# A decoder's last expert stage: routing by pieces between the units of one program

## The diff under test

The three programs ahead and the units become one program, unrolled. Every engine walks k from -22 over the 72 units (0 to 71), and routing is done for two groups (a pair, 1024 tokens) at a time, in pieces at fixed places ahead of the pair's first unit (18q): row statistics at -22 and -21, transposes at -16 and -13, logits at -13 and -10, exponent, logarithm and root at -9, -8 and -7, top two at -7 and -6. Only the first pair's pieces run before the units. Normalizing moves from VectorE to ScalarE. The top two are found by maxima, not by comparing all pairs of the 8 experts.

The `pC` matmul is gone. A pair's shares are transposed in f32, written to DRAM, and read back to all 128 partitions into `spread_share`, four transfers of two experts each for a group. The shares still reach the matmul of the biases, now one instead of two per sequence, at the end of a group. The result is added in two halves, and the last group's output is stored by two queues. TensorE waits for the first product's weights at unit 0 and for the second product's at its first second product (k = 2).

Cut to its core (removed code is in the listing above; the classes `Router`, `Shares` and the functions `choose_two` and `constants` go):

```diff
@@ moe_silu @@
+    PAIR = 2 * GB
+    UNITS = NG * N
+    PAIR_UNITS = 2 * N
+    FIRST = -22
+    SHARED_ROWS = 2 * 3 * E
+    CF = 64
+
+    def scheduled(k, at):
+        q, rest = divmod(k - at, PAIR_UNITS)
+        return q if rest == 0 and 0 <= q < NG // 2 else None
+
+    def later_for_first(k, at, first):
+        if k == first:
+            return 0
+        q = scheduled(k, at)
+        return q if q else None
...
+        pU = [c.ps(f"pU{i}", [P, GT]) for i in range(RING)]
+        pY = c.ps("pY", [P, GB, D])
+        turn = r.ps("turn", [P, DC, GT])
+        routes = r.ps("routes", [P, GT])
+        logits = routes[:, 0:PAIR * E].rearrange("p (b e) -> p b e", e=E)
+        share_turned = routes[0:PAIR * E, PAIR * E:PAIR * E + P]
+        cf_turned = routes[0:CF, GT // 2:GT].bitcast(f16)
...
+        eb, behind = c.sb("eb", [P, E]), c.sb("behind", [P, E])
+        spread_share = [c.sb(f"spread_share{i}", [P, E, GT]) for i in range(2)]
...
+                def keep_shares(q):
+                    sync.wait_ge(s["share_out"], q + 1)
+                    sync.dma_start(A["shares"][q], share_out[:, :]).then_inc(s["share_kept"], 16)
+                    sync.wait_ge(s["share_kept"], 16 * (q + 1))
+
+                def load_shares(g):
+                    if g >= 2:
+                        sync.wait_ge(hc_done, N * (g - 1))
+                    for n, landed in enumerate(spread_in[g % 2]):
+                        at = g % 2 * GB * E + n * PIECE * GB
+                        sync.dma_start(flat(spread_share[g % 2][:, n * PIECE:(n + 1) * PIECE, :]),
+                                       A["shares"][g // 2][at:at + PIECE * GB, :].rearrange("a t -> (a t)")
+                                       .partition_broadcast(P)).then_inc(landed, 16)
+
+                def store(g):
+                    sync.wait_ge(y_added, 2 * (g + 1))
+                    for at in range(HEAD_ROWS):
+                        store_rows(sync, at, g * GB, (g + 1) * GB)
+
+                for q in range(NG // 2):
+                    if q > 0:
+                        store(2 * q - 2)
+                    keep_shares(q)
+                    load_shares(2 * q)
+                    load_shares(2 * q + 1)
+                    if q > 0:
+                        store(2 * q - 1)
+                store(NG - 2)
+                sync.wait_ge(y_added, 2 * NG - 1)
+                for at in range(HEAD_ROWS):
+                    store_rows(sync, at, B - GB, B - GB // 2)
+                sync.wait_ge(stored, 16 * HEAD_ROWS * (NG + 1))
...
+                def invert(q):
+                    at = slice(q * PAIR, (q + 1) * PAIR)
+                    pool.wait_ge(s["ve"], q + 1)
+                    pool.tensor_tensor(rstd[:, at], ve[:, at], power[:, 0:PAIR], ALU.pow).then_inc(s["rstd"], 1)
...
+                def turn_shares(q):
+                    pe.wait_ge(s["share"], q + 1)
+                    pe.transpose(share_turned[:, :], share[:, :, :, :].rearrange("p a e b -> p (a e b)"), ident[:, :])\
+                      .then_inc(s["share_turned"], 1)
+
+                def turn_parts(g):
+                    pe.wait_ge(s["parts"], g // 2 + 1)
+                    pe.wait_ge(s["share_out"], g // 2 + 1)
+                    if g > 0:
+                        pe.wait_ge(s["cf"], g)
+                    for b in range(GB):
+                        last = pe.transpose(cf_turned[:, b * S:(b + 1) * S], parts[:, g % 2 * GB + b, :], ident16[:, :])
+                    last.then_inc(s["cf_turned"], 1)
+
+                def up(k):
+                    g, j = divmod(k, N)
+                    if k >= RING:
+                        pe.wait_ge(h_done, k - RING + 1)
+                    steps = [(dc, x, y) for dc in range(DC) for x, y in TERMS]
+                    for n, (dc, x, y) in enumerate(steps):
+                        last = pe.matmul(pU[k % RING][:, :], W1[x][:, j, dc, :],
+                                         (XH, XL)[y][:, dc, g * GT:(g + 1) * GT],
+                                         start=(n == 0), stop=(n == len(steps) - 1))
+                    last.then_inc(u_done, 1)
 
+                def down(k):
+                    g, j = divmod(k, N)
+                    pe.wait_ge(hl_done, k + 1)
+                    if j == N - 1:
+                        pe.wait_ge(s["cf"], g + 1)
+                    for b in range(GB):
+                        if j == 0 and g > 0 and b % 2 == 0:
+                            pe.wait_ge(y_added, 2 * g - 1 + b // 2)
+                        for n, (x, y) in enumerate(TERMS):
+                            last = pe.matmul(pY[:, b, :], (hh, hl)[x][k % RING][:, b * S:(b + 1) * S], W2[y][:, j, :],
+                                             start=(j == 0 and n == 0 and b % 2 == 0), stop=False, skip_group_check=True)
+                        if j == N - 1:
+                            at = (g * GB + b) * S
+                            last = pe.matmul(pY[:, b, :], cfT[:, at:at + S], b2_rows[0:CF, :], start=False, stop=False,
+                                             skip_group_check=True)
                     last.then_inc(down_done, 1)
 
-                def group(g, first):
-                    for j in range(N):
...
+                for k in range(FIRST, UNITS + 2):
+                    if k == 0:
+                        pe.wait_ge(split.low_done, 2)
+                    if 0 <= k < UNITS:
+                        up(k)
+                    q = later_for_first(k, -4, 2)
+                    if q is not None:
+                        turn_shares(q)
+                    for at, run in ((-16, lambda q: transpose(2 * q)),
+                                    (-13, lambda q: (weigh(2 * q), transpose(2 * q + 1))),
+                                    (-10, lambda q: weigh(2 * q + 1))):
+                        q = scheduled(k, at)
+                        if q is not None:
+                            if k < 0:
+                                pe.wait_ge(split.low_done, 1)
+                            run(q)
+                    for a in range(2):
+                        q = scheduled(k, 3 + a)
+                        if q is not None:
+                            turn_parts(2 * q + a)
+                    if k == 2:
+                        pe.wait_ge(split.low_done, 4)
+                        pe.wait_ge(s["b2_rows"], 1)
+                    if k >= 2:
+                        down(k - 2)
...
+                def norm(g, b0):
+                    act.wait_ge(s["shifted"], g // 2 + 1)
+                    if g >= 2:
+                        act.wait_ge(s["turned"], g - 1)
+                    for b in range(g * GB + b0, g * GB + b0 + 2):
+                        act.activation(rows[g % 2][:, b % GB, :], X[:, b, :], ACT.Identity, scale=rstd[:, b:b + 1],
+                                       bias=shift[:, b:b + 1]).then_inc(s["xn"], 1)
+
+                def rows_high(g):
+                    act.wait_ge(s["turned"], g + 1)
+                    act.activation(XH[:, :, g * GT:(g + 1) * GT], turn[:, :, :], ACT.Copy).then_inc(s["xh"], 1)
+
+                def exponent(q):
+                    act.wait_ge(s["ab"], q + 1)
+                    act.activation(ex[:, :, :], ab[:, :, :], ACT.Exp, scale=-1.0).then_inc(s["exp"], 1)
...
+                def take_shares(q):
+                    act.wait_ge(s["share_turned"], q + 1)
+                    if q > 0:
+                        act.wait_ge(s["share_kept"], 16 * q)
+                    act.activation(share_out[:, :], share_turned[:, :], ACT.Copy).then_inc(s["share_out"], 1)
+
+                def take_parts(g):
+                    act.wait_ge(s["cf_turned"], g + 1)
+                    act.activation(cfT[:, g * GT:(g + 1) * GT], cf_turned[:, :], ACT.Copy).then_inc(s["cf"], 1)
...
+                split.high(act)
+                act.activation(ident16[:, :], ident[:, :], ACT.Copy).then_inc(s["made"], 1)
+                act.wait_ge(s["tables_in"], 16 * TABLES)
+                for k in range(FIRST, UNITS + 1):
+                    if 0 <= k < UNITS:
+                        silu(k)
+                    if k >= 1:
+                        high(k - 1)
+                    for at, run in ((-18, lambda q: norm(2 * q, 0)), (-17, lambda q: norm(2 * q, 2)),
+                                    (-16, lambda q: rows_high(2 * q)),
+                                    (-15, lambda q: norm(2 * q + 1, 0)), (-14, lambda q: norm(2 * q + 1, 2)),
+                                    (-13, lambda q: rows_high(2 * q + 1)), (-9, exponent), (-8, logarithm), (-7, root),
+                                    (-4, take_shares), (3, lambda q: take_parts(2 * q)),
+                                    (4, lambda q: take_parts(2 * q + 1))):
+                        q = scheduled(k, at)
+                        if q is not None:
+                            run(q)
+                act.wait_ge(y_added, 2 * NG)
+                for at in range(HEAD_ROWS):
```

(200 more changed lines are left out.)

218 lines of the change are left out of this document (78 added, 140 removed).

## The computation

```python
h = layernorm(x)                                   # per token, over 256
shared = silu(h @ sW1 + sb1) @ sW2 + sb2           # 256 -> 128 -> 256
logits = einsum('btd,ed->bte', h, routing_W) + expert_bias       # 8 experts
activation = sqrt(softplus(logits))
top_vals, top_idx = top_k(activation, 2)
combine = sum(one_hot(top_idx, 8) * top_vals[..., None], axis=-2)
hdn = silu(einsum('nd,edh->enh', h, rW1) + rb1[:, None, :])      # every expert
y = einsum('enh,ehd->end', hdn, rW2) + rb2[:, None, :]
x = x + shared + einsum('ne,end->nd', combine, y)
```

## Baseline

| | |
|---|---|
| time, median of three | 1789.09 us |
| the profiled execution's own time | 1801.88 us |
| its span | 1800.2 us |
| last memset of the constants, start | 1485.60 us |
| last copy of the routing (`s_cfT`), start | 1571.29 us |
| first, last `s_pU` matmul, start | 1573.9, 1786.1 us |
| TensorE busy in 1500 to 1510 us, at granted clock 0.50 | 3.93 us, 16 matmuls |
| TensorE busy in 1540 to 1550 us, at granted clock 0.50 | 5.02 us, 189 matmuls |
| TensorE busy in 1640 to 1700 us, at granted clock 1.00 | 58.65 us of 60.00 |
| VectorE, ScalarE busy in 1640 to 1700 us | 27.71, 24.10 us |
| `a_pf`, a load of 512 KB, issue to landing | 4.0 us |
| whole span: TensorE, VectorE, ScalarE busy | 1308.9, 1085.2, 768.1 us |

### Its profile

The page is one execution under the profiler, slowest core; times in us unless marked ns, Lnnn a source line. Parts: engine busy times, 40 slices in busy tenths (PEclk is TensorE's granted clock), DMA queues, the critical chain, the costliest instruction groups (busy, mean ns, idle before and its releaser), DMA issues. The chain is left out here.

```text
span 1800.2 us, 33922 instructions
## 1 busy us (share of the span) xinstructions
PE 1308.9 (73%) x12427; PEld 1007.2 (56%) x12427; DVE 1085.2 (60%) x2003; ACT 768.1 (43%) x1302; POOL 740.7 (41%) x647
## 2 busy tenths in 40 slices
PE   3776737777874439999999538855788762299997
PEld 2555524666663428888888438622556542266665
DVE  4778744777764475555555492663788747644443
ACT  2455534566652513333333243231677761243443
POOL 1343336999983203444444232150677891000000
PEclk9877868888976559999999855556888865599999
DMA  4434376746630801222212260017633300000000
GB/s 176 131 120 130 113 175 127 120 95 124 101 48 16 361 9 54 62 63 62 60 61 61 101 232 1 2 33 120 137 69 61 61 2 0 1 13 19 16 23 24
DMA packets 96321, 143.49 MB, mean 80 GB/s; under 512 B 13108, under 2 KB 69558, under 8 KB 94136
## 3 DMA queue, kind: packets, MB, share of 16 engines
q1 hardware_dynamic: 87544, 116.95, 26.0%
q0 software_dynamic: 8640, 24.65, 4.4%
HBM read 85.56 MB, written 47.97 MB: 74 GB/s over the span
## 5 line engine op out<-in xcount | busy, mean ns | idle before, releaser
L2829 POOL TENSOR_TENSOR q_pl<-q_ex,q_ph 128x512 f16<-128x512 f32 x128 | 147.2, 1161 | 42.2 <-ACT q_ph L2790 41.5
L1776 POOL TENSOR_TENSOR r_siml<-r_sim,r_simh 128x512 f16<-128x512 f32 x128 | 146.0, 1162 | 15.3 <-ACT r_simh L1678 15.0
L1074 POOL DMA_INDIRECT expert_results<-mt_yout,m_deliver x78 | 77.4, 992 | 172.2 <-ACT mt_yout L1162 160.1
L2645 DVE TENSOR_REDUCE q_mx<-q_pS 128x4 f32<-128x512 f32 x128 | 86.6, 684 | 63.5 <-PE q_pS L2573 62.7
L1535 DVE TENSOR_TENSOR r_sim<-r_pS,r_causal 128x512 f32<-128x512 f32 x128 | 86.5, 681 | 54.2 <-PE r_pS L1449 50.4
L1107 PE MATMUL mt_pU<-mt_xh,m_w 128*128 128x256 f16 x624 | 116.2, 274 | 1.5 <-DVE mt_xl L1183 1.5
L1678 ACT ACTIVATE r_simh<-r_sim 128x512 f16<-128x512 f32 x128 | 80.0, 628 | 83.9 <-DVE r_sim L1535 79.7
L1107 PE MATMUL mt_pV<-mt_xh,m_w 128*128 128x256 f16 x624 | 115.4, 273 | 0.0
L1118 PE MATMUL mt_pY<-m_w,mt_hh 128*128 x624 | 106.4, 272 | 11.0 <-DVE mt_hl L1197 10.9
L3049 DVE TENSOR_TENSOR s_hc<-s_h,s_pC 128x512 f32<-128x512 f32 x64 | 44.0, 688 | 101.9 <-ACT s_h L3018 101.9
L1066 POOL DMA_INDIRECT mt_xin<-token_rows,m_fetch x78 | 76.0, 974 | 68.1 <-SPq L1058 44.6
(11 more groups left out here) (505 smaller groups left out, 4126.5 us busy)
## 6 DMA issues: line engine op xcount, KB each, us to landing
a_pf<-in_L_ffn_W SPq DMA_DIRECT2D x24, 512.0 KB, 4.0
m_w<-split_w SPq DMA_DIRECT2D x6, 2048.0 KB, 22.1
split_w<-a_ph SPq DMA_DIRECT2D x24, 256.0 KB, 2.0
split_w<-a_pl SPq DMA_DIRECT2D x24, 256.0 KB, 2.8
r_kstack<-k_bounce SPq DMA_DIRECT2D x48, 128.0 KB, 4.7
r_qstack<-q_bounce SPq DMA_DIRECT2D x48, 128.0 KB, 5.9
q_Q<-m_bounce SPq DMA_DIRECT2D x24, 256.0 KB, 6.1
X<-in_x SPq DMA_DIRECT2D x4, 1024.0 KB, 8.0
```

Of the source, the lines that this page charges most:

```text
L1074: pool.indirect_dma_start(results[:, :], bass.IndirectOffsetOnAxis(ap=deliver[:, at:at + 1], axis=0), yout[n % 2][:, a, :], None).then_inc ...
L1776: pool.tensor_tensor(siml[n % RING][:, :], sim[n % SIMS][:, :], simh[n % RING][:, :], ALU.subtract)\
L2645: dve.tensor_reduce(mx[:, at:at + UNIT], pS[n % 2][:, :, :], AX, ALU.max).then_inc(s["taken"], 1)
L2829: pool.tensor_tensor(pl[n % RING][:, :], ex[n % 3][:, :], ph[n % RING][:, :], ALU.subtract)\
```

## On the chip

New time over old: 0.9731, so faster.

The changed kernel takes 1742.63 us (median of four runs, 1740.78 to 1745.53) against 1788.86 us before; the ratio is 0.9731 with a 95% interval of 0.9708 to 0.9754. That is 46.2 us less. The time lies inside the forecast range, 13 us above the forecast time.

What follows compares the result with a forecast made beforehand. TensorE was taken to bound the units (busy 58.65 of 60 us), with serial routing ahead. About 60 us gained in front and about 7 us or less lost in the units were summed to about 59 us less: 1730 us, range 1713 to 1748.

Steps and rivals of the forecast that it cites:

- The front: Before the units: first weighted unit some 37 us after the start instead of 92, about 60 us gained.
- Norm, transposes, cuts and logits: Before the units: norm, transposes, high and low parts, logits of two groups one after the other, about 16 us.
- softplus and top two: Before the units: softplus and top two on 64 elements, with weight cuts between, 9 us.
- the shares' transpose, write and read back: Before the units, last stretch: transpose, write and read back of the shares, about 7 us.
- Four first products: Before the first weighted unit: four first products, about 6 us of TensorE work, already done by then.
- The matmul that spread the shares: In the units: without the 64 spreading matmuls, about 0.21 us apart at full clock, 14 us come back.
- The bias matmuls: In the units: half of the bias matmuls dropped gives 3 us back.
- Table loads: On ScalarE in the units: six loads of 1283 ns a pair, stalling TensorE 3 us a pair, some 10 us.
- the ring of three units: In the units: the ring of three swallows about 2 us of ScalarE's extra work from table loads.
- TensorE's share of the routing: In the units: transposes and logits of three pairs, some 4 us each at full clock, 12 us in all.
- The clock's restart: The clock's restart adds 2 us, counted with the units.
- reads of the shares too late for each group: Slower case: 2 MB broadcast reads over 35 us, not 23, hold every group over 12 us; over 1800 us in all.

## Looking back

### Why the prediction held, and where it missed

The forecast was 1730 us, with a range of 1713 to 1748 us; the changed kernel takes 1742.63 us, 46.2 us less than before. Which part of the kernel gains was forecast rightly; one term came out with the other sign, one wait had another holder, and the terms were added up wrongly.

**The main cause: the routing went from in front of the units to under them.** The routing of eight groups stood alone for 91.6 us, with TensorE busy for 24.6 us of it. Now the first product starts 17.9 us into the stage. With the changed kernel's own routing put back ahead of all units, and its instructions otherwise the same, the time was 1800.95 us, 10.8 us above the kernel before (1790.12 us beside it) and 58.3 us above the changed kernel's 1742.63 us. In its profile the front grew by 87.9 us, 29.3 us for each of the three further pairs, and what follows became only 25.0 us shorter, 8.3 us for each. So the hiding is worth about 58 us, and the cheaper top two, the norm on ScalarE and the missing matmul per unit don't add up to a gain on their own: with the routing in the open they end in a loss of 10.8 us.

**The front: about 60 us forecast, 57.1 measured, right in sum and in part by luck.** The first weighted unit was to start after 37 us and did so after 36.9 us (the stage begins at 1472.4 us, the multiplication by a share at 1509.3 us). Two terms of that sum missed by 3 us each and cancelled. Norm, transposes, cuts and logits took 12.8 us instead of 16 (1477.8 to 1490.5 us), and from the finished shares to the multiplication it took 9.9 us instead of 7 (1499.4 to 1509.3 us). Statistics and root with 5.4 us, and softplus and top two with 8.8 us, came near the 5 and 9 forecast. That last stretch was put down to the shares' transpose, write and read back. This was the wrong holder: in the chain of waits it is the second pair's statistics, root and norm. With these statistics moved into earlier gaps of VectorE, TensorE's idle stretch fell from 11.1 to 5.4 us and the stage became 3.4 us shorter. Only then did VectorE wait 3.88 us for the transfer, and the stretch took 7.1 us, as forecast for the transfer.

Four first products were to be done by then, and there were three: the program order puts the second pair's transposes and the first second product ahead of the fourth, and both had to wait. TensorE resumed at 38.4 us. 91.6 minus 38.4, plus 3.9 us for the three products, is 57.1.

**The matmul that spread the shares: 14 us back forecast, right.** Units follow one another in 2.60 us instead of 2.82 us, and 64 times 0.22 us is 14 us.

**The bias matmuls: 3 us back forecast, 3 us lost.** This is the term that failed in kind. Half as many are left, 32, but they have weights of 64 rows among neighbours of 128, and each lengthens the second product by 0.32 us (the 12 matmuls of one take 1.31 us, and with four bias matmuls among them 2.58 us). That is 10.2 us where 64 of 0.11 us took 7. With 128 rows instead, zero filled, the spacing around each fell from 0.42 to 0.22 us, the stage became 5.9 us shorter and the kernel took 1739.18 us, 3.5 us less. The Trainium skill, "TensorEngine Tiling (Array Packing)", section "Key Properties", says that changing the tiling mode drains TensorE; by that rule a 64-row matmul among full ones pays on both sides, and the trace agrees, with 0.1 us on each side at full clock. What made up for the loss is a wait that the forecast left out: TensorE waited 4.7 us for the additions of the result before and 1.4 us after, and the 1.4 us lie in the stretches with table loads, where they are counted below. The addition now comes in two halves; no run tried these halves by themselves.

**Table loads: 3 us a pair forecast, 2.4 us measured, right in kind and size.** In the three places where exponent, logarithm and root fall between units, a step took about 4.1 us (SiLU at 1535.19, 1539.28 and 1543.36 us) against 2.60 us, and TensorE lost 2.4 us in each place, 7.2 us in all; of the 4.4 us by which three such steps are longer, the ring of three units took up the other 2 us, as forecast. With copies in place of the functions in those pairs the holes closed and the kernel took 1735.36 us, 7.3 us less, with a stage 8.7 us shorter. Three pairs were put at some 10 us. The Trainium skill, "ScalarE activation tables: per-element evaluation and per-set limits", section "What a function is on this engine", puts functions of different sets one load of 1283 ns apart; the trace has the same 1283 ns.

**TensorE's share of the routing: 12 us forecast, about 14 us measured.** The forecast named transposes and logits, 4 us a pair. Eight transposes take 0.93 us and 24 logit matmuls 0.58 us at full clock, which is 3.0 us a pair, 9 us for three. The rest is what it didn't name: eight turns of the parts, 0.43 us each for four matmuls that are again 64 wide, the turns of the shares, and the lower clock at which the first eight transposes ran.

**The clock's restart: 2 us lost forecast, about 0.4 measured.** The forecast counted a new stretch at the lower clock and left out the old one. Before, the first twelve matmuls of the units took 4.28 us where they take 2.6 us at their later spacing of 0.216 us (mean granted clock 0.59 from 1574 to 1578 us), a loss of 1.7 us. After, TensorE ran 4.2 us at a granted clock of 0.50, a loss of 2.1 us.

**The addition of the terms was wrong.** 60 us gained in front and 7 us lost in the units make 53 us, or 1736 us; the forecast wrote 59 and 1730. The terms were better than their sum: the stage measured 57.1 gained, 5.5 lost, 0.4 lost at the end, together 51.2 us. For the units the terms above, with 4.7 us back from the additions, add up to 6 us lost, near the 5.5. So of the 13 us by which 1730 missed, 6 are this slip and about 2 the terms; the rest is the point below.

**What stays open: 5 us.** The stage is 51.2 us shorter between two profiled executions, the medians differ by 46.2 us. The profiled execution of the kernel before took 1801.88 us, 13 us above its median; that of the changed kernel took 1740.78 us, 2 us below its own. The unchanged stages ahead ended at 1482.3 and 1472.4 us in these two, and between 1465.6 and 1478.3 us in the other four profiles. Subtracting from each median the kernel's stage and the 1.7 to 1.9 us by which its time exceeds its span leaves about 1470 us for the kernel before and for the one with all routing ahead, and 1474 to 1477 us for the four with hidden routing. This takes the stage to be as long in the median run as in the profiled one, which nothing shows for the kernel before. Whether the 5 us are more than scatter, one profile of each can't say, and no run took it apart.

The forecast named one way to come out slower, reads of the shares too late for each group. It did not occur: once the units run, TensorE is full for 40.4 us on end with DMA at 119 GB/s.

### What to carry to other kernels

When one engine is full in the main part and idle in a preparation of other engines, the preparation is worth cutting into pieces and laying between the units even if the pieces are dearer than the batch: here they were dearer in the open by 11 us and, hidden, won 46. Then look at the two ends of the hiding: what the program order puts before the first unit that the first unit doesn't need, and functions on ScalarE that force a table change and back in a step that has no slack. A matmul shortened from 128 to 64 rows among full ones was dearer here; filling it up with zeros was cheaper.

### What the runs showed of the hardware that was not expected

- One 64-row matmul among 128-row ones costs 0.20 us more than the same matmul filled up to 128 rows (spacing 0.42 against 0.22 us, at full clock).
- How long TensorE stays at the lower clock after an idle stretch differs from kernel to kernel. In three kernels in which it resumed 38.4 or 38.5 us into the stage, the slow spacing of matmuls lasted about 4.2, 5.3 and 3.0 us (0.43 us for 512 columns, and 0.21 us from then on); in one that resumed at 32.8 us, it lasted 7.8 us. Starting 5.6 us sooner brought full clock only 2 us sooner there, which is no more than this scatter.
- Routing in the open also runs at the lower clock: the granted clock was 0.50 (1.2 GHz) over 105.8 us in which TensorE was busy for 25.9 us, and eight transposes took 1.94 us there and 1.07 us between full units, at 1.00 (2.4 GHz). The Trainium skill, "TensorE: Matmul & The Clock Gate", section "Part 1: The HAM clock gate (the "warmup" mystery)", says that the lower of the two clocks is the resting state and that activity releases the higher one; the trace agrees.
